# Attention mixing in 64x64 TensorE tiles and two parts, a norm's scaling moved to ScalarE, and new orders of work

**Trace summary.** The page is one execution under the profiler, slowest core; times in us unless marked ns, Lnnn a source line. Parts: engine busy times, 40 slices in busy tenths (PEclk is TensorE's granted clock), DMA queues, the critical chain, the costliest instruction groups (busy, mean ns, idle before and its releaser), DMA issues.

```text
span 3529.7 us, 111650 instructions
## 1 busy us (share of the span) xinstructions
PE 3262.3 (92%) x42916; PEld 2098.7 (59%) x42916; DVE 2974.2 (84%) x3179; ACT 2088.4 (59%) x3321; POOL 2444.9 (69%) x2590
## 2 busy tenths in 40 slices
PE   5899589999999999999999999999999999999984
PEld 3555356666666665666665666666656666666653
DVE  5777579898898988888888888888888988889875
ACT  3666356666565665656666666665656656666652
POOL 0000378887887877877887878877878878788861
PEclk9999789999999999999999999999999999999997
DMA  2000011111211111111111111112111111111111
GB/s 67 2 0 0 1 32 27 34 33 36 51 40 35 33 33 52 34 42 35 33 32 46 45 39 34 31 26 55 46 34 32 28 48 48 41 32 26 33 36 35
DMA packets 92818, 120.93 MB, mean 34 GB/s; under 512 B 24896, under 2 KB 43072, under 8 KB 92480
## 3 DMA queue, kind: packets, MB, share of 16 engines
q1 hardware_dynamic: 81680, 102.45, 11.6%
q10 hardware_dynamic: 10800, 13.87, 1.4%
HBM read 19.75 MB, written 2.10 MB: 6 GB/s over the span
## 4 chain that ended last, share of the span: by engine, by line
PE 55%; DVE 16%; issue 10%; ACT 4%; POOL 1%; SPq 1%; DMA 1%; DVEq 0%; ACTq 0%; POOLq 0%
PE quad L671 16%; PE rest L764 8%; PE rest L706 6%; PE rest L721 6%; PE quad L684 4%; PE rest L744 4%; PE rest L819 4%; DVE area_d L1736 3%; PE quad L805 3%; DVE area_d L1720 3%; PE rest L746 3%; DVE sumsq L1711 2%; DVE row_max L1743 2%; ACT L1252 1%; PE rest L699 1%
## 5 line engine op out<-in xcount | busy, mean ns | idle before, releaser
L1395 POOL TENSOR_TENSOR area_d<-area_d 128x1024 f32<-128x1024 f32 x384 | 908.6, 2366 | 132.0 <-DVE area_d L1720 118.5
L1404 POOL TENSOR_TENSOR area_d<-area_d,rnorm 128x1024 f32<-128x1024 f32 x384 | 746.0, 1943 | 31.1
L671 PE MATMUL quad<-w_qkv_sb,shifted 128*128 128x512 f32 x1536 | 736.6, 602 | 19.1 <-ACT v_odd L1106 9.0
L721 PEld LDWEIGHTS rest<-ident_f,area_d 128*128 128x128 f32 x3072 | 361.0, 141 | 291.2 <-issue 215.2
L1070 ACT ACTIVATE squares<-quad 128x1024 f32<-128x1024 f32 x384 | 393.3, 1024 | 232.8 <-PE quad L671 232.8
L1720 DVE TENSOR_TENSOR area_d<-quad,table 128x1024 f32<-128x1024 f32 x384 | 467.3, 1217 | 50.9 <-ACT squares L1070 39.8
L1736 DVE TENSOR_TENSOR area_d<-quad,table 128x1024 f32<-128x1024 f32 x384 | 467.1, 1216 | 48.9 <-ACT squares L1070 46.4
L721 PE MATMUL rest<-ident_f,area_d 128*128 128x128 f32 x3072 | 478.9, 278 | 20.5 <-POOL area_d L1404 9.8
L1711 DVE TENSOR_REDUCE sumsq<-squares 128x16 f32<-128x1024 f32 x384 | 460.1, 1208 | 11.1 <-issue 11.1
L1099 ACT ACTIVATE area_c<-rest 128x512 f32<-128x512 f32 x384 | 226.8, 591 | 345.1 <-PE rest L721 344.8
L671 PEld LDWEIGHTS quad<-w_qkv_sb,shifted 128*128 128x128 f32 x1536 | 271.5, 192 | 245.8 <-issue 217.0
(11 more groups left out here) (150 smaller groups left out, 5276.4 us busy)
## 6 DMA issues: line engine op xcount, KB each, us to landing
band<-area_c SPq DMA_DIRECT2D x1440, 64.0 KB
w_qkv_sb<-in_w_qkv ACTq DMA_DIRECT2D x15, 512.0 KB, 4.2
w_o_sb<-in_w_o ACTq DMA_DIRECT2D x5, 512.0 KB, 4.8
resid<-in_x SPq DMA_DIRECT2D x4, 512.0 KB, 5.9
result<-resid SPq DMA_DIRECT2D x4, 512.0 KB, 3.2
w_sb<-in_w ACTq DMA_DIRECT2D x5, 341.0 KB, 3.7
w_qkv_sb<-in_w_qkv SPq DMA_DIRECT2D x3, 512.0 KB, 6.5
w_sb<-in_w ACTq DMA_DIRECT2D x5, 192.0 KB, 2.5
```

What stands on the lines that cost most here:

```text
L671: last = mm(unit_ps[u % 2][:, i * CHUNK:(i + 1) * CHUNK], shifted[odd][:, tile * P:(tile + 1) * P], w_qkv_sb[:, at:at + CHUNK], start=True ...
L721: last = mm(turn_ps[:, i * P:(i + 1) * P], rotated[:, u, at:at + P], ident_f[:, :], start=True, stop=True, is_transpose=True)
L1395: tt(rotated[:, u, :], rotated[:, u, :], by_sin[:, u % 2, :], ALU.add).then_inc(rotation_done, 1)
L1404: tt(unit, unit, rnorm[:, tile, side, :].unsqueeze(2).broadcast_to([P, HEADS, HEAD_DIM]), ALU.mult)\
```

**Old kernel.**

| what | value |
|---|---|
| time, median of three runs | 3528.06 us |
| the profiled execution: time, span | 3531.57 us, 3529.7 us |
| TensorE matmul busy, share of the span | 3262.3 us, 92% |
| VectorE busy | 2974.2 us, 84% |
| GpSimd busy | 2444.9 us, 69% |
| ScalarE busy | 2088.4 us, 59% |
| chain of waits: TensorE, VectorE, issue | 55%, 16%, 10% |
| mean granted TensorE clock | 0.983 |

**Computes.**

```python
def local_attention(q, k, v):                # per head
    bk2, bv2 = look(bk), look(bv)            # a window and the one before: 64 keys
    sim = einsum('bhwie,bhwje->bhwij', bq, bk2) * QK_SCALE
    attn = softmax(where(mask, -max, sim), -1)
    out = einsum('bhwij,bhwje->bhwie', attn, bv2)      # the mixing
...
def ffn_layer(x, g, bln, W1, b1, W2, b2):
    mu = x.mean(-1, keepdims=True)
    var = ((x - mu) ** 2).mean(-1, keepdims=True)
    xn = (x - mu) / sqrt(var + 1e-05) * g + bln        # the feed-forward norm
    hg = xn @ W1 + b1
    ...
```

**Patch.** The mixing: a matmul took 128 keys by 64 features against 160 or 128 columns of `band`. Now it takes 64 keys by 64 features against 96 columns (64 for the last), so the four quarters of the array can hold four of them. Half the keys go to one PSUM bank and half to the other, and a second part, `mix_rest`, adds the other half of the keys to each bank, after a wait for the first part.

```diff
+            def mix_half(odd, j, phase):
+                for i in range(MIX_PAIRS // 2):
+                    for tile in range(TILES):
+                        for half in range(2):
+                            bank = half ^ phase
+                            keys = slice(half * HALF_ROWS, (half + 1) * HALF_ROWS)
+                            first = tile * TILE_WINDOWS + half * 2
+                            end = min(first + 3, TILES * TILE_WINDOWS)
+                            pair = j * MIX_PAIRS + bank * (MIX_PAIRS // 2) + i
+                            for side in range(2):
...
+                                last = mm(wide_half[bank][rows, i * TOKENS + first * WINDOW:i * TOKENS + end * WINDOW],
+                                          v_sb[odd][keys, tile, feats],
+                                          band[keys, first + tile:end + tile, at:at + WINDOW],
+                                          start=phase == 0 and i == 0 and tile == 0, stop=phase == 1,
+                                          skip_group_check=True)
+                return last
             def mix(layer, seq, odd, place, j):
...
-                cut = (TILE_WINDOWS + 1) * WINDOW
-                for i in range(MIX_PAIRS):
...
-                        mm(wide[rows, i * TOKENS:i * TOKENS + cut], v_sb[odd][:, 0, feats],
-                           band[:, 0:TILE_WINDOWS + 1, at:at + WINDOW], start=True, stop=False, skip_group_check=True)
-                        last = mm(wide[rows, i * TOKENS + P:(i + 1) * TOKENS], v_sb[odd][:, 1, feats],
-                                  band[:, TILE_WINDOWS + 1:, at:at + WINDOW], start=False, stop=True,
-                                  skip_group_check=True)
-                last.then_inc(mixed, 1)
+                pe.sem_inc(mix_seen, 1)
+                mix_half(odd, j, 0).then_inc(half_mixed, 1)
+
+            def mix_rest(layer, seq, odd, place, j):
+                n = layer * SEQS + seq
+                pe.wait_ge(half_mixed, nth(n, MIXES, j))
+                pe.sem_inc(mix_seen, 1)
+                mix_half(odd, j, 1).then_inc(mixed, 1)
```

```diff
+            def ff_scale(layer, pair, kind):            # ScalarE
...
+                for c in range(ff_chunks):
+                    at = slice(c * P, (c + 1) * P)
+                    last = av(ff_xs[:, at], ff_xc[:, at], ACT.Copy, scale=ff_rstd[:, c:c + 1])
+                last.then_inc(ff_scaled, 1)
             def ff_power(layer, pair, kind):            # GpSimd
...
+                ts(ff_var[:, :], ff_ss[:, :], 1.0 / DIM, EPS, ALU.mult, ALU.add).then_inc(ff_eps, 1)
             def ff_variance(layer, pair, kind):         # VectorE
...
-                ts(ff_var[:, :], ff_ss[:, :], 1.0 / DIM, EPS, ALU.mult, ALU.add).then_inc(ff_eps, 1)
-            def ff_scale(layer, pair, kind):
...
-                tt(ff_chunked(ff_xs), ff_chunked(ff_xc),
-                   ff_rstd[:, :].unsqueeze(2).broadcast_to([P, ff_chunks, P]), ALU.mult).then_inc(ff_scaled, 1)
```

The lists of all engines are put in a new order. Each pair of mix parts has another piece between them, except where none was left to put; of TensorE's list, for example:

```diff
                 if spots[1]:
-                    turn_unit(*of(spots[1], 1), 3, 0)
                     mix(*of(spots[1], 0), 0)
                     turn_unit(*of(spots[1], 1), 3, 1)
+                    mix_rest(*of(spots[1], 0), 0)
...
+                if spots[1]:
+                    mix(*of(spots[1], 0), 1)
                 if spots[2]:
                     ff_turn_normed(*spots[2])
                 if spots[1]:
-                    mix(*of(spots[1], 0), 1)
+                    mix_rest(*of(spots[1], 0), 1)
```

More of the change, by code:

```diff
@@ L236, in build @@
         probs_ready, probs_turned = sem("probs_ready"), sem("probs_turned")
+        squares_seen = sem("squares_seen")
+        half_mixed, mix_seen = sem("half_mixed"), sem("mix_seen")
         band_ready = [sem(f"band_ready{t}") for t in range(TILES)]
@@ L723, in turn_unit @@
                 last.then_inc(turned, 1)
+            def mix_half(odd, j, phase):
[8 more added lines that the diff above has]
+                            for side in range(2):
+                                rows = slice(side * HEAD_DIM, (side + 1) * HEAD_DIM)
+                                at = (side * PAIRS + pair) * WINDOW
+                                feats = slice((2 * pair + side) * HEAD_DIM, (2 * pair + side + 1) * HEAD_DIM)
+                                last = mm(wide_half[bank][rows, i * TOKENS + first * WINDOW:i * TOKENS + end * WINDOW],
[4 more added lines that the diff above has]
+                return last
             def mix(layer, seq, odd, place, j):
@@ L840, in fused_step @@
                     project(*of(spots[0], 0), spots[0][1], starts(spots[0]), 2)
+                if spots[1]:
+                    turn_unit(*of(spots[1], 1), 3, 0)
                 if spots[2]:
@@ L863, in fused_step @@
                     ff_up_of(*spots[2], 0)
+                    ff_up_of(*spots[2], 1)
                 if spots[0]:
@@ L866, in fused_step @@
                 if spots[2]:
-                    ff_up_of(*spots[2], 1)
                     ff_up_of(*spots[2], 2)
@@ L874, in fused_step @@
                     project(*of(spots[0], 1), spots[0][1], starts(spots[0]), 1)
-                    turn_unit(*of(spots[0], 0), 3, 0)
                 if spots[1]:
@@ L878, in fused_step @@
                 if spots[0]:
+                    turn_unit(*of(spots[0], 0), 3, 0)
                     project(*of(spots[0], 1), spots[0][1], starts(spots[0]), 2)
-                    turn_unit(*of(spots[0], 0), 3, 1)
                 if spots[1]:
@@ L883, in fused_step @@
                 if spots[0]:
+                    turn_unit(*of(spots[0], 0), 3, 1)
+                if spots[1]:
+                    mix_rest(*of(spots[1], 1), 0)
+                if spots[0]:
                     project(*of(spots[0], 1), spots[0][1], starts(spots[0]), 3)
                     scores(*of(spots[0], 0), 1)
+                    project_v(*of(spots[0], 1), starts(spots[0]), 0)
+                    turn_unit(*of(spots[0], 1), 0, 0)
                 if spots[2]:
                     ff_down_of(*spots[2])
-                if spots[0]:
-                    turn_unit(*of(spots[0], 1), 0, 0)
                 if spots[1]:
@@ L892, in fused_step @@
                 if spots[0]:
-                    project_v(*of(spots[0], 1), starts(spots[0]), 0)
                     turn_unit(*of(spots[0], 1), 0, 1)
+                if spots[1]:
+                    mix_rest(*of(spots[1], 1), 1)
+                if spots[0]:
                     project_v(*of(spots[0], 1), starts(spots[0]), 1)
@@ L1139, in ff_square @@
                 av(ff_sq[:, :], ff_xc[:, :], ACT.Square).then_inc(ff_squared, 1)
+            def ff_scale(layer, pair, kind):
+                e = layer * FF_STEPS + pair
+                act.wait_ge(ff_rstd_done, nth(e, 1, 0))
+                act.wait_ge(ff_ss_done, nth(e, 1, 0))
+                for c in range(ff_chunks):
+                    at = slice(c * P, (c + 1) * P)
+                    last = av(ff_xs[:, at], ff_xc[:, at], ACT.Copy, scale=ff_rstd[:, c:c + 1])
+                last.then_inc(ff_scaled, 1)
             def ff_affine(layer, pair, kind):
@@ L1200, in fused_step @@
                 if spots[1]:
+                    take_unit(*of(spots[1], 1), 0, 1)
                     take_v(*of(spots[1], 1), 0)
-                    take_unit(*of(spots[1], 1), 0, 1)
+                if spots[2]:
+                    take_out(*of(spots[2], 1), 1)
+                if spots[1]:
+                    logarithms(*of(spots[1], 1), 1)
                     take_v(*of(spots[1], 1), 1)
@@ L1208, in fused_step @@
                 if spots[1]:
+                    take_unit(*of(spots[1], 1), 1, 0)
                     first_guess(*of(spots[1], 1), 1)
-                    take_unit(*of(spots[1], 1), 1, 0)
                 if spots[0]:
@@ L1215, in fused_step @@
                     take_unit(*of(spots[1], 1), 2, 0)
-                if spots[0]:
-                    shift(*of(spots[0], 1), spots[0][1])
                 if spots[2]:
@@ L1222, in fused_step @@
                 if spots[0]:
+                    shift(*of(spots[0], 1), spots[0][1])
+                if spots[1]:
+                    take_unit(*of(spots[1], 1), 2, 1)
+                if spots[0]:
                     logarithms(*of(spots[0], 0), 0)
                 if spots[1]:
-                    take_unit(*of(spots[1], 1), 2, 1)
+                    take_unit(*of(spots[1], 1), 3, 0)
                 if spots[0]:
@@ L1229, in fused_step @@
                 if spots[1]:
-                    take_unit(*of(spots[1], 1), 3, 0)
+                    take_unit(*of(spots[1], 1), 3, 1)
+                    take_out(*of(spots[1], 0), 0)
                 if spots[2]:
                     ff_square(*spots[2])
+                if spots[0]:
+                    square(*of(spots[0], 0), 3)
                 if spots[1]:
-                    take_out(*of(spots[1], 0), 0)
-                    take_unit(*of(spots[1], 1), 3, 1)
                     exponentials(*of(spots[1], 1), 0)
```

(76 more changed lines are left out.)

**Estimate beforehand.** TensorE was taken to bound the fused steps. Shorter mixes, 0.66 to 0.86 us each over 192 mixes, save 127 to 165 us; a third off leaves about 110 us gained, 3418 us, range 3360 to 3490.

**After the run.** The edit saved 2.3% of the run time.

The changed kernel takes 3449.05 us (median of four runs, 3445.18 to 3451.97), against 3528.9 us for the kernel before beside it: a ratio of 0.9773, 95% interval 0.9757 to 0.979, or 79.9 us less.

A forecast was written before the change was run, and what follows sets the result against it.

The forecast's parts named there:

- TensorE bounds the step and VectorE does not become the limit: Fused steps: TensorE busy 60.48 of 61.88 us; VectorE, 56.12 us, falls to about 53.4 and need not bind.
- Four tiles at once save 127 to 165 us: Mix matmuls: four run at once, 704 column times instead of 1152, saving 0.66 to 0.86 us in each of 192 mixes.
- The rival that the tiles run only two at once: Mix: small tiles run two at once, 2.64 us a mix, about 92 us more, near 3620 us; chance of slower 0.09.
- A mix of 1.3 to 1.5 us, a third taken off for waits: Mix: falls from 2.16 us, loads not holding it much above that; a third off the saving leaves about 110 us.
- The norm's way brings little, VectorE's relief is only room: Feed-forward norm: VectorE loses 2.76 us a step, 132 us over 48 steps; the norm's way gets not much shorter.
- New orders may open waits: TensorE's order: the two mix parts each wait for something, and new orders may open waits; covered by the third taken off.

**Why the prediction was right, and where it was right for the wrong reason.**

The forecast was 110 us less, 3418 us, within 3360 to 3490; 79.9 us less were measured, 3449 us. Direction and range held. The sum under them was made of terms that do not all stand, and that it came this near is in part luck: a cost that was put too low, by 56 us at least, and a gain that was left out, of 43 to 52 us, nearly cancel. The sum also has a slip: a third off 127 to 165 us leaves 85 to 110 us, and the forecast took the upper end.

**The main cause.** About half of the gain is the norm's move off VectorE: alone, in the old kernel with the old mix and the old orders, it took 42.6 us off (ratio 0.9872, 0.9847 to 0.9896), because TensorE then hardly waited for VectorE any more (48.1 us of such waits became 5.2). With the new orders and the old mix undivided it is 51.5 us. The other 28.4 us are the mix in 64x64 tiles and two parts, which is a large gain less a large cost: with old tiles in two parts the changed kernel took 3586 us, with the new ones 3449, so the tiles bring 140 us (each time as its difference to the kernel before, measured beside it); with the old mix undivided it took 3475 us, so the split costs 111 us of them. The shares depend on what is counted first: with the new mix and lists in place, putting the norm back on VectorE cost 173 us.

**TensorE bounds the step and VectorE does not become the limit: held.** TensorE is busy 59.05 us of an inner step of 59.30, VectorE 52.45 us.

**Four tiles at once save 127 to 165 us: held, but only between kernels with the mix in two parts** (140 us). Against the undivided old mix, which the forecast meant, the new mix brings 28.4 us. The changed mix runs more than two tiles at once: a part holds 1408 columns and takes 0.80 us to the start of the next work. A projection of 1024 columns takes 1.72 us, 1.68 ns a column, so one tile at a time would need 2.37 us and two at a time 1.18 us. The rival that the tiles run only two at once, with 3620 us, fell.

**A mix of 1.3 to 1.5 us, a third taken off for waits: the step that was mis-sized.** A mix is two parts of 0.80 us, and each extra part also delays the work behind it. The reserve of a third, 55 us at most, stood against 111 us, measured with the old tiles. Of these, 67.8 us remained when the wait between the parts was taken away; they are in the main the changes of TensorE between small tiles and the full array (0.36 us for each extra part, four in a step). The other 43.5 us went with that wait. What the wait costs with the new tiles, which need it, no run shows. The forecast spoke of waits, but counted none of the changes from one kind of work to another.

**The norm's way brings little, VectorE's relief is only room: this failed.** The forecast let VectorE shrink "in step with TensorE" and gave the move no term. But TensorE idled 1.08 us of each inner step before, and 48.1 us of waits between 600 and 3400 us were for VectorE, ahead of the mix and of the last piece of the feed-forward's up projection. With the norm's move alone these fell to 5.2 us and TensorE's idle time to 0.15 us a step, its work unchanged. VectorE was not the limit by busy time, but it stood in the way at two places of the step.

**New orders may open waits: half right.** The forecast let the new orders open waits on TensorE and gave them no size of their own. No new wait for another engine of note appeared in the inner steps. The waits that grew are outside them, in the steps that fetch code: 36.8 us at the scores with no semaphore behind it, 14.7 before, and 14.6 us for GpSimd ahead of the transposes, 2.8 before. Why the first grew is open. All steps together exceed the inner step's length by 82 us instead of 49, which takes 33 us back from the 113 us that 47 shorter inner steps would give.

**What to carry to other kernels.**

Smaller TensorE tiles that run side by side gained about what their columns had forecast here (140 us of 127 to 165), but each change between them and full-array work has its own price (0.36 us there and back here), so keep small-tile work in one piece or count the pieces. An engine that is not the busiest can still hold the busiest up at a few places: count those waits, not only busy shares, before calling work taken from it "only room" (1.08 us of a step of 61.74 us was such waiting here, and taking it away brought about half of the gain). Time the steady step and the steps outside the loop apart: a wait of TensorE for its own results was free in the one and cost 43.5 us in the other.

**What the runs showed of the hardware that was not expected.**

- A TensorE wait for its own earlier matmuls, with four transposes between, cost nothing in the inner steps (62.21 against 62.23 us) and 43.5 us in the rest of the run, as issue time without a releaser (32.5 us at the scores against 10.5). Why is open; those steps fetch code (8 packets in one step, 1 in three inner steps).
- TensorE's instructions of a step rose from 820 to 947, and the excess over the inner steps was 82 us; with 820 and the same two parts it was 76. The number of instructions made little of it.
- A VectorE operation on 128x4 elements took 952 ns in the median beside GpSimd's work, and in 41 of 48 cases ended 0.02 or 0.03 us after the GpSimd multiplication that it met; with none in its way it took 170 ns. GpSimd does it in 198 ns. Four ScalarE scalings of 388 ns replace a VectorE operation of 1809 ns, 692 at its shortest.
- With the norm put back on VectorE, TensorE stood 3.06 us ahead of a mix part; the granted clock behind that was 0.50, and the part took 1.48 us instead of 0.81.
